# Fused tokenizer, attention and gated expert stage: six last-stage turns inside the last six attention turns

## The edit

- Last-stage turns -3 to 2 are issued with attention turns 33 to 38. In turns 36 to 38 attention's transposes of the sums (and their copies, `turned`) are put in the middle of the last-stage turn.
- `b_out` is the second half of the bank of `b_ot`; the transposes wait for `a_h`. The last stage's banks are dealt out anew: `b_down` moves from the bank of `b_turn` to that of `b_kv`.
- Both stages lie in one block; the last stage has `rsum`, `on` and `on_t` of its own, and uses `pr_t[1]`.
- The coefficients of the first four tiles are computed together, in four parts, behind attention turns 29 to 32.

```diff
-HEAD = range(TILES - 2, TILES + 1)
+HEAD = range(TILES - 4, TILES + 2)
...
     for i in range(first + unroll * turns, TILES + back):
-        body(i, i % unroll)
-        if then:
-            then(i)
...
+        if tail:
+            tail(i)
+        else:
+            body(i, i % unroll)
+
+
+def in_tail(body, head, i):
+
+    p, turn = i % 2, i - HEAD[0] - 3
+    if i not in HEAD:
+        body(i, p)
+    elif turn < 0:
+        body(i, p)
         head(turn, turn % 2)
+    else:
+        body(i, p, 2)
+        head(turn, turn % 2, lambda: body(i, p, 3))
...
-        b_xt, b_qk, b_v, b_s, b_o, b_ot, b_out = bank[0], (bank[1], bank[7]), *bank[2:7]
+        b_xt, b_qk, b_v, b_s, b_o, b_ot = bank[0], (bank[1], bank[7]), *bank[2:6]
+        b_out = b_ot[:, D:2 * D]
...
+            def turned(i):
+
+                if real(i, -1):
+                    pe.wait_ge(a_on, i)
+                    wait(pe, a_h, i - 1)
+                    for c in range(KC):
+                        last = nc.tensor.transpose(b_ot[:, c * P:(c + 1) * P],
+                                                   on[:, :, :].rearrange("p h d -> p (h d)")[:, c * P:(c + 1) * P],
+                                                   ident[:, :])
+                    last.then_inc(a_onps, 1)
...
+        def first_coefficients(pool, part):
+
+            wide = [P, AHEAD]
+            mean, rs, nm, rr = (cf_all[:, 0:AHEAD, k:k + 1].squeeze(2) for k in (MEAN, RS, NM, RR))
+            if part == 0:
+                pool.wait_ge(a_keep, AHEAD)
+                nc.gpsimd.tensor_copy(var4[:, :], rs).then_inc(p_mv, AHEAD)
+                pool.wait_ge(p_mv, AHEAD)
+                nc.gpsimd.tensor_tensor(rr, var4[:, :], ln_eps[:, :].to_broadcast(wide), ALU.add).then_inc(p_var, AHEAD)
+                pool.wait_ge(p_var, AHEAD)
+                nc.gpsimd.tensor_tensor(rs, rr, neghalf[:, 0:AHEAD], ALU.pow).then_inc(p_rs, AHEAD)
...
-        b_turn, b_q, b_kv, b_we, b_s3, b_o3, b_hn = bank[0], bank[1], bank[2], bank[3:5], bank[5], bank[6], bank[7]
-        b_down, b_gate, b_wo = b_turn[:, D:D + P], b_q[:, D:D + E], b_hn[:, 0:D]
+        b_q, b_s3, b_o3, b_turn, b_we, b_hn, b_kv = bank[0], bank[1], bank[2], bank[3], bank[4:6], bank[6], bank[7]
+        b_down, b_gate, b_wo = b_kv[:, 0:P], b_q[:, D:D + E], b_hn[:, 0:D]
...
             def _(pe):
-                head = ffn_pe(pe)
-                tiles_in_order(pe, attn_pe(pe), 2, 3, start=-1, then=lambda i: in_tail(head, i))
+                body, head = attn_pe(pe), ffn_pe(pe)
+                tiles_in_order(pe, body, 2, 3, last_ahead=4, start=-1, tail=lambda i: in_tail(body, head, i))
+                tiles_in_order(pe, head, 2, 3, start=3)
...
+                def tail(i):
+
+                    body(i, i % 2)
+                    if HEAD[0] - 4 <= i < HEAD[0]:
+                        first_coefficients(pool, i - HEAD[0] + 4)
+                    if i in HEAD:
+                        turn = i - HEAD[0] - 3
+                        head(turn, turn % 2)
+
+                tiles_in_order(pool, body, 2, 3, start=-1, last_ahead=8, tail=tail)
+                tiles_in_order(pool, head, 2, 3, last_ahead=AHEAD, start=3)
```

More of the change, by code:

```diff
@@ L58, in settle, with tiles_in_order @@
     eng.wait_ge(sem, 1)
-def tiles_in_order(eng, body, back, ahead, unroll=2, last_ahead=None, start=None, then=None):
+def tiles_in_order(eng, body, back, ahead, unroll=2, last_ahead=None, start=None, tail=None):
     first = -(-(back + 1) // unroll) * unroll
@@ L71, in tiles_in_order @@
     for i in range(first + unroll * turns, TILES + back):
-        body(i, i % unroll)
-        if then:
-            then(i)
-def in_tail(head, i):
-    if i in HEAD:
-        turn = i - HEAD[-1] - 1
+        if tail:
[8 more added lines that the diff above has]
+        body(i, p)
         head(turn, turn % 2)
+    else:
+        body(i, p, 2)
+        head(turn, turn % 2, lambda: body(i, p, 3))
 def real(i, k):
@@ L291, in scores, with body @@
                 return last
-            def body(i, p):
+            def turned(i):
[7 more added lines that the diff above has]
+                    last.then_inc(a_onps, 1)
+            def body(i, p, part=None):
+                if part == 3:
+                    return turned(i)
                 if real(i, 0):
@@ L306, in body @@
                         pe.wait_ge(bvec_ready, 1)
-                    rows_times(b_out[:, 0:D], on_h, on_l, lambda c: outw_h[:, c, :], lambda c: outw_l[:, c, :]).then_inc(a_out, 1)
+                    rows_times(b_out, on_h, on_l, lambda c: outw_h[:, c, :], lambda c: outw_l[:, c, :]).then_inc(a_out, 1)
                 if real(i, 1):
@@ L325, in body, with turned @@
                                lambda c: inw_l[:, c, 0:2 * D], slice(0, 2 * D)).then_inc(a_qkm, 1)
[L326 to L332, removed]
+                if part != 2:
+                    turned(i)
             return body
         def attn_act(act):
+            def turned(i):
+                if real(i, -1):
+                    act.wait_ge(a_onps, i)
+                    wait(act, a_out, i - 1)
+                    nc.scalar.activation(on_h[:, :, :], b_ot[:, 0:D], ACT.Copy).then_inc(a_onh, 1)
             def body(i, p, part=None):
+                if part == 3:
+                    return turned(i)
                 if real(i, 3) and part != 1:
@@ L378, in attn_dve, with turned, body @@
             o3 = b_o[:, 0:H * 17].rearrange("p (h d) -> p h d", d=17)
-            def body(i, p):
+            def turned(i):
+                if real(i, -1):
+                    dve.wait_ge(a_onh, i)
+                    wait(dve, a_out, i - 1)
+                    nc.vector.tensor_tensor(on_l[:, :, :], b_ot[:, 0:D], on_h[:, :, :], ALU.subtract).then_inc(a_onl, 1)
+            def body(i, p, part=None):
+                if part == 3:
+                    return turned(i)
                 if real(i, 0):
@@ L388, in body @@
                     hi = h_all[:, bass.ds(i - 2, 1), :].squeeze(1)
-                    nc.vector.scalar_tensor_tensor(out=hi, in0=b_out[:, 0:D], scalar=1.0 / WS, in1=hi,
+                    nc.vector.scalar_tensor_tensor(out=hi, in0=b_out, scalar=1.0 / WS, in1=hi,
                                                    op0=ALU.mult, op1=ALU.add).then_inc(a_h, 1)
@@ L779, in build @@
         on_h, on_l = halves("on_t", [P, KC, P])
+        frsum = sb("frsum", [P, H])
+        fon = sb("fon", [P, H, HD])
+        fon_h, fon_l = halves("fon_t", [P, KC, P])
         mv3 = sb("mv3", [P, 2])
@@ L782, in build @@
         vtmp = sb("vtmp", [P, 1])
+        var4 = sb("var4", [P, AHEAD])
         ms = sb("ms", [P, 1])
@@ L811, in build @@
             sem(n) for n in ("p_mv", "p_var", "p_rs", "p_ms", "p_mse", "p_rms", "p_rr", "p_all"))
+        def first_coefficients(pool, part):
[8 more added lines that the diff above has]
+                nc.gpsimd.tensor_tensor(rs, rr, neghalf[:, 0:AHEAD], ALU.pow).then_inc(p_rs, AHEAD)
+            if part == 1:
+                pool.wait_ge(p_rs, AHEAD)
+                nc.gpsimd.tensor_tensor(rr, var4[:, :], rs, ALU.mult)
+                nc.gpsimd.tensor_scalar(nm, mean, -1.0, None, ALU.mult).then_inc(p_ms, AHEAD)
+                pool.wait_ge(p_ms, AHEAD)
+                nc.gpsimd.tensor_tensor(nm, nm, rs, ALU.mult)
+                nc.gpsimd.tensor_tensor(rr, rr, rs, ALU.mult).then_inc(p_mse, AHEAD)
+            if part == 2:
+                pool.wait_ge(p_mse, AHEAD)
+                nc.gpsimd.tensor_tensor(var4[:, :], rr, rms_eps[:, :].to_broadcast(wide), ALU.add).then_inc(p_rms, AHEAD)
+                pool.wait_ge(p_rms, AHEAD)
+                nc.gpsimd.tensor_tensor(rr, var4[:, :], neghalf[:, 0:AHEAD], ALU.pow).then_inc(p_rr, AHEAD)
+            if part == 3:
+                pool.wait_ge(p_rr, AHEAD)
+                nc.gpsimd.tensor_tensor(cf_all[:, 0:AHEAD, NR:NR + 1].squeeze(2), rr, nm, ALU.mult)
+                nc.gpsimd.tensor_tensor(rr, rr, rs, ALU.mult).then_inc(p_all, AHEAD)
         def ffn_coefficients(pool, j):
             at = bass.ds(j, 1)
+            if isinstance(j, int) and j == AHEAD:
+                pool.wait_ge(p_all, AHEAD)
             nc.gpsimd.tensor_copy(mv3[:, :], cf_all[:, at, 0:2].squeeze(1)).then_inc(p_mv, 1)
@@ L859, in experts @@
                     wait(pe, f_comb, (i - 2) * STEPS + s - 1)
+                    if isinstance(i, int) and i == 2 and s == 1:
+                        pe.wait_ge(a_h, TILES)
                     rows_times(b_we[s % 2][:, :], *h2_t[p], lambda c: we_h[:, c, s * EP:(s + 1) * EP, :],
@@ L879, in sums, with body @@
                         last = nc.tensor.matmul(b_o3[q, pair * 32:pair * 32 + 32], v48[p][q, pair, 16:48],
-                                                pr_t[0][q, pair, :], start=True, stop=True)
+                                                pr_t[1][q, pair, :], start=True, stop=True)
                 return last
-            def body(i, p):
+            def body(i, p, middle=None):
                 if real(i, 0):
```

(44 more changed lines are left out.)

## What the kernel has to compute

```python
h = einsum('bhid,oi,od->bho', x, weighted_sum, weight)      # "tok"
h = concatenate([h, txt], axis=1)
# attention over the 8 sequences of one position, 16 heads of 16
q, k, v = split(layernorm(h) @ in_proj_weight.T + in_proj_bias, 3)
attn = softmax(l2_normalize(q) @ l2_normalize(k).T * ls)
h = h + ((attn @ v) * head_scale) @ out_w.T + out_b
# last stage ("ffn"), on x = layernorm(h), which is also added back
a = rmsnorm(x, gamma1)
q = a @ Wq + bq;  kv = (a @ Wdown + bdown) @ Wup + bup
out = softmax(q @ k.T / 4) @ v            # the 16 heads of one token with each other
x = x + out @ Wo + bo
h2 = rmsnorm(x, gamma2);  gate = softmax(h2 @ Wg + bg)
h = h + x + einsum('btd,edf,bte->btf', h2, We, gate)        # 8 experts, all of them
```

## The kernel as it stood

| | |
|---|---|
| Time, median of 3 (lowest to highest) | 841.62 us (840.92 to 843.73) |
| The profiled execution: its time, its span | 842.31 us, 840.5 us |
| Mean granted TensorE clock | 0.974 |
| Busy share of PE, DVE, ACT, POOL | 92%, 87%, 40%, 49% |

### One profiled run, no edit

The page is one execution under the profiler, slowest core; times in us unless marked ns, Lnnn a source line. Parts: engine busy times, 40 slices in busy tenths (PEclk is TensorE's granted clock), DMA queues, the critical chain, the costliest instruction groups (busy, mean ns, idle before and its releaser), DMA issues.

```text
span 840.5 us, 48630 instructions
## 1 busy us (share of the span) xinstructions
PE 777.3 (92%) x20348; PEld 516.1 (61%) x20348; DVE 730.3 (87%) x1702; ACT 335.5 (40%) x874; POOL 413.3 (49%) x1158
## 2 busy tenths in 40 slices
PE   4999978998989899976899999999999999999998
PEld 3888755666666666654556666665666566666654
DVE  5799578899999999964789999999999999999997
ACT  4577333444444444422333333333333333333331
POOL 1331355566666666672445544554455545554321
PEclk9999998999999999975899999999999999999999
DMA  9985000000000000000000000000000000000000
GB/s 328 335 230 190 1 4 4 1 0 0 0 0 0 0 0 0 2 4 3 4 16 16 6 12 12 12 6 12 12 12 12 6 12 12 12 6 13 13 17 20
DMA packets 17062, 28.33 MB, mean 34 GB/s; under 512 B 3475, under 2 KB 12259, under 8 KB 17003
## 3 DMA queue, kind: packets, MB, share of 16 engines
q1 hardware_dynamic: 17002, 27.49, 10.1%
HBM read 22.64 MB, written 4.83 MB: 33 GB/s over the span
## 4 chain that ended last, share of the span: by engine, by line
PE 52%; DVE 1%; issue 1%; ACT 0%; POOL 0%; ACTq 0%
PE bank L197 12%; PE bank L199 10%; PE bank L198 10%; PE bank L868 6%; PE bank L879 6%; PE bank L895 2%; PE bank L933 2%; PE bank L886 2%; PE bank L939 1%; PE bank L919 1%; PE bank L920 1%; DVE sc L1041 0%; DVE smax L1038 0%; DVE acc L1026 0%; DVE res L1026 0%
## 5 line engine op out<-in xcount | busy, mean ns | idle before, releaser
L197 PE MATMUL bank<-we_h,h_t_h 128*128 128x512 f16 x296 | 113.0, 382 | 0.2
L199 PE MATMUL bank<-we_h,h_t_l 128*128 128x512 f16 x296 | 112.2, 379 | 0.0
L198 PE MATMUL bank<-we_l,h_t_h 128*128 128x512 f16 x296 | 112.2, 379 | 0.0
L1026 DVE SCALAR_TENSOR_TENSOR acc<-bank,gate,acc 128x256 f32<-128x256 f32 x222 | 105.4, 475 | 7.0 <-PE bank L199 2.5
L197 PE MATMUL bank<-tokw_h,x_t_h 128*128 128x256 f16 x256 | 70.8, 277 | 11.4 <-DVE x_t_l L643 11.4
L198 PE MATMUL bank<-tokw_l,x_t_h 128*128 128x256 f16 x256 | 70.7, 276 | 0.0
L199 PE MATMUL bank<-tokw_h,x_t_l 128*128 128x256 f16 x256 | 70.7, 276 | 0.0
L879 PEld LDWEIGHTS bank<-pr_t,v 32*32 32x32 f32 x4736 | 48.0, 105 | 33.6 <-issue 33.6
L466 POOL TENSOR_TENSOR rt<-rn 128x32 f32<-128x32 f32 x111 | 26.6, 240 | 80.9 <-DVE rn L441 75.1
L868 PEld LDWEIGHTS bank<-kv_t,fq_t 32*32 32x32 f32 x4736 | 48.8, 107 | 17.7 <-issue 17.7
L879 PE MATMUL bank<-pr_t,v 32*32 32x32 f32 x4736 | 56.5, 194 | 2.7 <-issue 2.6
(11 more groups left out here) (207 smaller groups left out, 2231.0 us busy)
## 6 DMA issues: line engine op xcount, KB each, us to landing
xbuf<-in_x SPq DMA_DIRECT2D x32, 512.0 KB, 5.4
out<-res SPq DMA_DIRECT2D x36, 128.0 KB
we_s<-in_we SPq DMA_DIRECT2D x4, 512.0 KB, 7.0
inw<-in_in_w SPq DMA_DIRECT2D x1, 768.0 KB, 11.3
wrep<-in_w_rep SPq DMA_DIRECT2D x1, 512.0 KB, 4.9
h_all<-in_txt SPq DMA_DIRECT2D x1, 512.0 KB
wst<-in_wst_in SPq DMA_DIRECT2D x1, 256.0 KB, 2.7
outw<-in_out_w SPq DMA_DIRECT2D x1, 256.0 KB, 11.1
```

What stands on the lines that cost most here:

```text
L197: nc.tensor.matmul(dst, a_h(c), b_h(c), start=start and c == 0, stop=False)
L198: nc.tensor.matmul(dst, a_h(c), b_l(c), start=False, stop=False)
L199: last = nc.tensor.matmul(dst, a_l(c), b_h(c), start=False, stop=stop and c == chunks - 1)
L1026: op = nc.vector.scalar_tensor_tensor(out=(res if e == E - 1 else acc)[:, :], in0=b_we[s % 2][:, k * D:(k + 1) * D], scalar=gate[p][:, e:e ...
```

## On the chip

New time over old: 0.9888, so faster.

| | before | after |
|---|---|---|
| Time, median (lowest to highest), runs of both side by side | 842.67 us (840.92 to 844.19) | 833.28 us (829.93 to 836.31) |
| The profiled execution: its time, its span | 842.31 us, 840.5 us | 829.93 us, 828.1 us |
| Mean granted TensorE clock of it | 0.974 | 0.987 |
| Busy share of PE, DVE | 92%, 87% | 93%, 88% |

The ratio is 0.9888, with a 95% interval of 0.9843 to 0.9934: faster by 9.4 us, about 1.1%. The profiled execution of after is the fastest of its four, so its trace flatters the change by some 3 us.

What follows compares the result with a forecast made beforehand. Nothing was full before; VectorE would become the limit in the merged turns. Its 39.6 us of work plus 8 us of stalls gave 47.6 instead of 63.2 us, 15.6 less: 841.6 to 826.0 us, range 818 to 834.

Steps and rivals of the forecast that it cites:

- What bounds the place, and what is moved: Attention turn 33 to last-stage turn 3: 78.3 us, no engine full; last-stage turns 0 to 2 move into attention turns 36 to 38.
- forecast 39.6: VectorE's work, in us, in the 63.2 us of the stretch that follow attention turns 33 and 34.
- the 15.0 of the prediction: Attention turns 33 and 34, at the start of the stretch, keep their 15.0 us.
- The stalls: Chain inside a merged last-stage turn only partly covered: 2 us of stall in each of four turns, 8 us.
- Stalls that the overlap was to fill: Merged turns fill stalls such as TensorE's 2.46 us for lat_l; the 2.07 us stand at the block boundary is dropped.
- VectorE as the limit: In the merged turns VectorE, with 39.6 us of work, becomes the limit; with no stalls the time would be 818 us.
- the forecast 62.6: Stretch from turn 33 to last-stage turn 3: 15.0 us kept, then 47.6 us instead of 63.2.
- The low clock as a way to lose: Clock stays low through the merged turns; TensorE's 47.9 us of busy time sets the pace with stalls beside it: about 832 us.
- No cost of the new waits: Shared output-product bank's waits end early, counted as nothing; in the slower case (chance 0.03) about 0.2 us per attention turn.
- Nothing outside the stretch: Steady last-stage turns, whose work is the same, counted as no change; the whole 15.6 us gain lies in the stretch.

## Looking back

### Why the prediction was right in direction and too high in size

The kernel became faster, 833.3 against 842.7 us (ratio 0.9888, 0.9843 to 0.9934), at the upper end of the forecast 818 to 834 us. The main cause is the overlap of last-stage turns 0 to 2 with attention turns 36 to 38. With only the first three turns merged, as before the change, and the rest of the change kept, the kernel took 839.4 us, against 833.7 us for the changed kernel on the same chip; in traces of equal clock the stretch from attention turn 33 to last-stage turn 3 is 76.9 against 71.3 us.

- **What bounds the place, and what is moved.** The prediction read a stretch of 78.3 us with nothing full, and moved three turns into it. That held. The stretch fell to 68.8 us in one trace and 71.3 us in another. The work of VectorE from attention turn 35 on was 39.75 us, forecast 39.6, and turns 33 and 34 took 14.2 us from maximum to maximum (13.7 before; the 15.0 of the prediction end 1.3 us behind the maximum of turn 35). The boundary between the blocks, where TensorE had stood 2.07 us, is gone.
- **The stalls: the step that failed.** "I estimate 2 us of stall in each of four turns, 8 us." This was a round number that no row gave. VectorE stood 14.9 us of 54.7 in the faster trace, and 17.1 of 56.9 us in the slower one. That term alone is 6.9 to 9.1 us too small, and a gain of 15.6 us in the stretch became 9.5 and 6.9 us.
- **Stalls that the overlap was to fill.** The prediction had the merged turns fill stalls such as the 2.46 us in which TensorE waited for the lower half of the latent. They did not. TensorE stood 4.9 us for it before, and 5.3 and 4.6 us after in two traces. The longest, 2.52 us in turn 0, came from ScalarE's copies of the latent, which are issued behind an exponential that itself waited 2.71 us; with the copies first it was 0.98 us.
- **VectorE as the limit.** It was not. TensorE stood 10.8 us in the same 54.7 us, at a granted clock of 0.84, and no engine was full. Three limits seem to lie close together: waits for other engines, the clock, and stands for which the profile shows no wait. With ScalarE's latent copies put ahead of the exponential, the stands for them fell from 5.3 to 2.2 us, but the stretch was 69.1 us, against 68.8 and 71.3 us in two traces of the changed kernel. With 54 unread matmuls in TensorE's stands the clock rose to 0.93 in the stretch, but stands for which the profile shows no wait grew from 2.4 to 5.7 us, and the stretch was again 69.1 us. With these 54 and, besides, 624 small matmuls left out for 33 wide ones (results left out with them), the clock was 1.00, the stands without a wait 0.2 us, and the stretch 66.3 us. So 2.5 to 5 us of the stretch are the clock and the stands without a wait together, read from one trace each. Another 3.7 us, from 66.3 down to the forecast 62.6, stay unexplained. VectorE still stood 12.5 of 52.4 us there, but TensorE, with the added matmuls, worked 49.8 of them. Whether the chain over ScalarE, VectorE and GpSimd or TensorE's added work held that kernel is open, and no run took the chain away.
- **The low clock as a way to lose.** The prediction named it: the clock stays low, TensorE's 47.9 us of busy time set the pace with stalls beside it, and the time is about 832 us. The slower trace of the changed kernel looks like that: a clock of 0.73, TensorE busy 48.3 of 56.9 us. In the faster one the clock was 0.84, TensorE busy 43.9 of 54.7 us; so that much clock was worth 2.2 us from turn 35 on. But with the clock brought up by the 54 unread matmuls the median fell by only 1.1 us (832.6 against 833.7), within the spread, so the clock alone is not what was lost. The Trainium skill, "TensorE: Matmul & The Clock Gate", section "HAM oscillation — how this bites in real kernels", says that waits of TensorE between bursts send it back to the low clock. The traces agree: in the kernel with 624 small matmuls left out and no fillers, TensorE stood 1.77 and 1.32 us, and behind these stands, at about 367 us, the clock fell; with fillers in the stands (0.38 and 0.45 us were left) it was 1.00 throughout. Once down, it stayed at 0.50 from 370 to 385 us, in which TensorE did not stand at all.
- **No cost of the new waits.** Away from the low-clock stretches, attention turns in the loops took 7.0 to 7.2 us and last-stage turns 11.8 to 12.0 us, before and after; the wait for `a_h` in front of the transposes, the new one of the shared bank, shows in no list of waits.
- **Nothing outside the stretch.** The sum had no gain there, but with only three turns merged the kernel was 4.4 us faster than before, and just 1.4 us of that lie in the stretch of its trace. In that trace attention ahead of turn 33 is 2.8 us shorter than before, and last-stage turns 3 to 36 are 1.2 us shorter. Ahead of the stretch, one trace of before has the clock at 0.50 at 142 to 146 us, where that of three merged turns has 1.00; but the 238.0 us of before lie within the 235.3 to 239.1 us of the seven traces of kernels with the change. Behind it, before has two stands without a wait of 0.52 and 0.47 us in the first turns of the loop, and after has none above 0.2; but two kernels with the change and other instructions on TensorE have such stands again, and there it took 12.84 and 12.82 us from the maximum of last-stage turn 3 to that of turn 4, as before (12.99) and not as after (11.79). So neither gain belongs to the overlap. Whether they come from the layout of the program or from differences between executions stays open; no run took the two apart. The forecast did not count them, and they made up for part of the stalls that were set too small: that the time came as near as it did is in part luck.

### What to carry to other kernels

Merging the end of one pipeline with the start of the next is worth what the chain inside the merged turn leaves of it. Do not set that to a round number of microseconds: follow one merged turn through the order of each engine, above all where a short copy is issued behind an instruction that waits for another chain. Where TensorE stands often and its matmuls are small, three things answer together (waits, clock, instruction supply), and removing one of them shows the next; so an experiment on one alone says little on what the three cost together. And look in the first trace whether a stand-in takes the place of time or only of instructions: here 16 of 64 small matmuls took 0.69 us where all 64 took 0.76, and the wide ones put in for the rest were added work.

### What the runs showed of the hardware

- **Stands without a wait.** In written-out code TensorE stood with no wait that the profile shows, in the middle of runs of equal small matmuls, and at the same place of the program in different executions. Behind 60 of 64 score matmuls it stood 1.49 us where these 60 had taken 0.72 us (high clock), and 0.75 us in another execution where they had taken 1.07 us (low clock); with the latent copies first it stood 1.72 us there, behind 0.72 us. With 624 small matmuls left out for 33 wide ones, and fillers in the stands in both kernels, the stands without a wait fell from 5.7 to 0.2 us. That they are waits for instructions is what this suggests; no row shows it directly. The Trainium skill, "Runtime: NRT & Kernel Launch", section "Instruction fetch mechanics", says that instructions come in blocks by a transfer of the sequencer's own, and that this is hidden because instructions are issued more slowly than they are loaded. The traces do show an instruction queue that moves blocks of about 16 KB (9 packets, 0.15 MB, from 359 to 400 us of the trace after). If the stands are waits for such blocks, it is not hidden here: 5.7 us in a stretch of 69.1 us, with small matmuls issued at one in about 11 ns.
- **The start of attention differs between executions.** After a stand of about 3.2 us in front of attention's first scores the clock fell, and came back at different times. From the first attention maximum to turn 33 it took 235.3 to 239.1 us in eight traces, the two of one program at 235.5 and 235.7. In the trace at 239.1 us the clock was 0.50 from 115 to 125 us; in that of the changed kernel, at 235.5 us, it was 0.83 and 1.00 in the same two windows. Differences of 3 us between whole times are of this size, and so the stretch is the better measure where two single traces are compared.
- **Matmuls at either clock.** A run of 64 score matmuls is shown as 0.75 us at 1.00 and 1.08 us at 0.50. Matmuls of 256 columns started every 0.11 us at 1.00 and every 0.21 us at 0.50. These small matmuls lose less by the low clock than wide ones (0.33 of 0.75 us, against about double). Nor is their number what they cost: a run of 16, one in four of the 64, is shown as 0.69 us at 1.00.
